# Six transformer layers on eight cores: a new order for the second half of a pass

### What does this kernel compute?

```python
def attn_layer(x, Wqkv, qs, ksc, Wo):
    b, n, _ = x.shape
    qkv = x @ Wqkv
    q, k, v = jnp.split(qkv, 3, -1)
    ...
    q = l2norm(q) * qs
    k = l2norm(k) * ksc
    ...
    q = q * cos * scale + rotate_half(q) * sin * scale
    inv = 1.0 / scale
    k = k * cos * inv + rotate_half(k) * sin * inv
    out = local_attention(q, k, v)
    out = out.transpose(0, 2, 1, 3).reshape(b, n, INNER)
    return out @ Wo
...
for i in range(DEPTH):
    x = attn_layer(shift_tokens(x), Wqkv[i], q_scale[i], k_scale[i], Wo[i]) + x
    x = ffn_layer(shift_tokens(x), ln_g[i], ln_b[i], W1[i], b1[i], W2[i], b2[i]) + x
```

### What was edited?

The projections, their squares, sums and rotations go in pairs on every engine. In the middle passes, mixes 1 and 2 follow each other: mix 1 goes to the two `p_turn` banks, mixes 0, 2 and 3 to the score banks. The attend's groups 2 and 3 stand together at the end of the pass, behind the last sums of squares and the last windows. ScalarE, VectorE and GpSimd get orders that match. The steps ahead of pass 1 keep their order. No instruction is added to or taken from the arithmetic; the waits of a mix change with its banks.

```diff
@@ -1211,7 +1211,7 @@
 
         def mix_bank(it, v, odd):
 
-            return p_turn[:, odd, :] if it == ITEMS - 1 and v % 2 else p_score[odd]
+            return p_turn[:, odd, :] if it and v == 1 or it == ITEMS - 1 and v == 3 else p_score[odd]
 
         def mix_from(it, w):
             return mix_bank(it, w // 2, w % 2).rearrange("p (w h n) -> p h w n", w=2, n=WINDOW)
@@ -1343,22 +1343,11 @@
                     for queries in range(2):
                         make_next_tables(layer_of(n), queries)
                 if n < ITEMS:
-                    add_halves(n, 0)
-                    add_halves(n, 1)
-                    rotate(n, 0)
-                    rotate(n, 1)
-                    add_halves(n, 2)
-                    add_halves(n, 3)
-                    rotate(n, 2)
-                    add_halves(n, 4)
-                    rotate(n, 3)
-                    rotate(n, 4)
-                    add_halves(n, 5)
-                    rotate(n, 5)
-                    add_halves(n, 6)
-                    rotate(n, 6)
-                    add_halves(n, 7)
-                    rotate(n, 7)
+                    for m in range(0, PROJ, 2):
+                        add_halves(n, m)
+                        add_halves(n, m + 1)
+                        rotate(n, m)
+                        rotate(n, m + 1)
                 if prepares(it):
 
                     pool.wait_ge(laid, PROJ * (n + 1))
@@ -1568,33 +1557,31 @@
                 if attends:
                     copy_mix(it, 0)
                 if makes:
+                    copy_windows(n, 0)
+                    copy_windows(n, 1)
                     square(n, 0)
                     square(n, 1)
-                    copy_windows(n, 0)
-                    copy_windows(n, 1)
                 if attends:
                     copy_mix(it, 2)
-                if makes:
-                    square(n, 2)
-                    invert_norms(n, 0)
-                    square(n, 3)
-                if attends:
                     copy_mix(it, 4)
                 if makes:
-                    square(n, 4)
-                if attends:
-                    copy_mix(it, 6)
+                    invert_norms(n, 0)
+                    square(n, 2)
+                    square(n, 3)
                 if prepares(it):
                     take_next_products(layer_of(it) + 1, 0)
+                if attends:
+                    copy_mix(it, 6)
                 if makes:
+                    invert_norms(n, 1)
+                    square(n, 4)
                     square(n, 5)
-                    invert_norms(n, 1)
                     pair_queries(n, 0)
+                    pair_queries(n, 1)
+                    invert_norms(n, 2)
                     square(n, 6)
-                    pair_queries(n, 1)
+                    square(n, 7)
                     copy_windows(n, 2)
-                    square(n, 7)
-                    invert_norms(n, 2)
                 if prepares(it):
                     round_next_weights(layer_of(it) + 1, 0)
                 if makes:
@@ -1807,25 +1794,26 @@
                     scale(n, 1)
                 if attends:
                     copy_mix(it, 3)
+                    copy_mix(it, 5)
                 if makes:
                     scale(n, 2)
+                    scale(n, 3)
                     lay(n, 0)
-                if attends:
-                    copy_mix(it, 5)
-                if makes:
-                    scale(n, 3)
                     lay(n, 1)
-                    scale(n, 4)
                 if attends:
                     copy_mix(it, 7)
                 if makes:
+                    scale(n, 4)
                     scale(n, 5)
                     lay(n, 2)
                     lay(n, 3)
                     scale(n, 6)
                     scale(n, 7)
-                    for m in range(4, PROJ):
-                        lay(n, m)
+                    lay(n, 4)
+                    lay(n, 5)
+                if makes:
+                    lay(n, 6)
+                    lay(n, 7)
 
         @block.tensor
         def _(pe):
@@ -1957,7 +1945,14 @@
 
             def mix(it, v):
 
-                mixes_copied = v - 1 if it == ITEMS - 1 else v
+                if it == 0:
+                    mixes_copied = v
+                elif it == ITEMS - 1:
+                    mixes_copied = v - 1
+                else:
+                    mixes_copied = (0, 0, 1, 3)[v]
+                if it and v == 1 and it + 1 < ITEMS:
+                    pe.wait_ge(xw_set, 3 * (it + 1) + 2)
                 if mixes_copied > 0:
                     pe.wait_ge(mixed_a, PAIRS_OF_WINDOWS * it + mixes_copied)
                     pe.wait_ge(mixed_v, PAIRS_OF_WINDOWS * it + mixes_copied)
@@ -2145,43 +2140,41 @@
                     project(n, 1)
                 if attends:
                     mix(it, 1)
+                    mix(it, 2)
                 if makes:
                     sum_squares(n, 0)
+                    sum_squares(n, 1)
                     project(n, 2)
-                    sum_squares(n, 1)
                     project(n, 3)
-                if attends:
-                    mix(it, 2)
+                if prepares(it):
+                    pe.wait_ge(mixed_a, PAIRS_OF_WINDOWS * it + 2)
+                    pe.wait_ge(mixed_v, PAIRS_OF_WINDOWS * it + 2)
+                    multiply_next_weights(layer_of(it + SEQS), 0)
+                if attends:
+                    mix(it, 3)
                 if makes:
+                    sum_squares(n, 2)
+                    sum_squares(n, 3)
                     project(n, 4)
-                    sum_squares(n, 2)
-                if attends:
-                    mix(it, 3)
-                if prepares(it):
-                    pe.wait_ge(xw_set, 3 * n + 2)
-                    multiply_next_weights(layer_of(it + SEQS), 0)
-                if makes:
                     project(n, 5)
-                    sum_squares(n, 3)
                 if attends:
                     attend(it, 0)
                 if makes:
+                    sum_squares(n, 4)
+                    sum_squares(n, 5)
                     project(n, 6)
-                    sum_squares(n, 4)
+                    project(n, 7)
                 if attends:
                     attend(it, 1)
                 if makes:
+                    sum_squares(n, 6)
+                    sum_squares(n, 7)
+                    pe.wait_ge(mixed_a, PAIRS_OF_WINDOWS * it + 2)
                     if prepares(it):
                         pe.wait_ge(vo_set, 4 * layer_of(it + SEQS) + 2)
                     turn_windows(n, 2)
-                    project(n, 7)
-                    sum_squares(n, 5)
                 if attends:
                     attend(it, 2)
-                if makes:
-                    sum_squares(n, 6)
-                    sum_squares(n, 7)
-                if attends:
                     attend(it, 3)
 
 def add_and_store(nc, x, tiles, out):
```

More of the change, by code:

```diff
@@ L1570, in _ @@
                 if makes:
+                    copy_windows(n, 0)
+                    copy_windows(n, 1)
                     square(n, 0)
                     square(n, 1)
-                    copy_windows(n, 0)
-                    copy_windows(n, 1)
                 if attends:
                     copy_mix(it, 2)
-                if makes:
-                    square(n, 2)
-                    invert_norms(n, 0)
-                    square(n, 3)
-                if attends:
                     copy_mix(it, 4)
                 if makes:
-                    square(n, 4)
+                    invert_norms(n, 0)
+                    square(n, 2)
+                    square(n, 3)
+                if prepares(it):
+                    take_next_products(layer_of(it) + 1, 0)
                 if attends:
                     copy_mix(it, 6)
-                if prepares(it):
-                    take_next_products(layer_of(it) + 1, 0)
                 if makes:
+                    invert_norms(n, 1)
+                    square(n, 4)
                     square(n, 5)
-                    invert_norms(n, 1)
                     pair_queries(n, 0)
+                    pair_queries(n, 1)
+                    invert_norms(n, 2)
                     square(n, 6)
-                    pair_queries(n, 1)
+                    square(n, 7)
                     copy_windows(n, 2)
-                    square(n, 7)
-                    invert_norms(n, 2)
                 if prepares(it):
@@ L2147, in _ @@
                     mix(it, 1)
+                    mix(it, 2)
                 if makes:
                     sum_squares(n, 0)
+                    sum_squares(n, 1)
                     project(n, 2)
-                    sum_squares(n, 1)
                     project(n, 3)
-                if attends:
-                    mix(it, 2)
-                if makes:
-                    project(n, 4)
-                    sum_squares(n, 2)
```

(11 more changed lines are left out.)

### Where does the old version spend its time?

One profiled execution on the slowest core, in us unless ns is written; L12 is line 12 of the kernel. 1 busy time (PEld: TensorE's weight loads), 2 busy tenths in 40 slices (PEclk: granted clock), 3 DMA queues, 4 the chain that ended last, 5 costly groups with the idle time before them and its releaser, 6 DMA issues. The chain is left out here.

```text
span 622.2 us, 14687 instructions; the slowest of 8 cores (602.2 to 622.2 us)
## 1 busy us (share of the span) xinstructions
PE 596.7 (96%) x5514; PEld 475.4 (76%) x5514; DVE 432.1 (69%) x867; ACT 372.7 (60%) x735; POOL 328.2 (53%) x314
## 2 busy tenths in 40 slices
PE   9999998996999999999999999999999999999987
PEld 7666675784778787888878888788887888878875
DVE  5777746678774966859668587686876857768632
ACT  4776756644654737667376574765846657465452
POOL 2720000056882953869538695385962958728310
PEclk9998999987899999999899999999989999899999
DMA  8300000035231044220442204422035220311300
GB/s 207 113 1 1 2 2 2 0 120 156 55 85 36 17 121 174 69 69 18 119 176 68 70 13 120 179 69 70 5 107 201 65 73 1 102 36 43 94 1 17
DMA packets 33061, 44.78 MB, mean 72 GB/s; under 512 B 5344, under 2 KB 31968, under 8 KB 32224
## 3 DMA queue, kind: packets, MB, share of 16 engines
q1 hardware_dynamic: 19168, 31.26, 17.5%
q10 hardware_dynamic: 13824, 12.59, 6.2%
HBM read 18.41 MB, written 0.26 MB: 30 GB/s over the span
## 5 line engine op out<-in xcount | busy, mean ns | idle before, releaser
L293 POOL TENSOR_TENSOR t_w_attn<-t_w_attn 128x256 f32<-128x256 f32 x96 | 79.2, 828 | 134.7 <-ACT t_w_attn L282 127.2
L298 POOL TENSOR_TENSOR t_attn_in<-t_v_attn 128x512 f32<-128x512 f32 x96 | 130.5, 1369 | 21.9 <-DVE f_laid_k L1637 13.3
L1987 PE MATMUL t_ps<-t_y_t,t_w_vo 128*128 128x256 f32 x384 | 102.0, 416 | 0.8 <-ACT t_y_t L1454 0.8
L1301 POOL TENSOR_TENSOR f_prob<-f_prob,f_rden 128x512 f32<-128x512 f32 x48 | 50.0, 1042 | 85.8 <-DVE f_rden L1659 85.8
L1987 PEld LDWEIGHTS t_ps<-t_y_t,t_w_vo 128*128 128x128 f32 x384 | 80.3, 210 | 14.5 <-ACT t_y_t L1454 1.4
L288 DVE TENSOR_TENSOR t_v_attn<-t_ps,t_straight 128x512 f32<-128x512 f32 x96 | 65.8, 685 | 34.9 <-ACT t_w_attn L282 22.1
L282 ACT ACTIVATE t_w_attn<-t_ps 128x512 f32<-128x512 f32 x96 | 57.1, 596 | 38.2 <-PE t_ps L277 35.5
L275 PE MATMUL t_ps<-t_xs_hi,t_wqk_hi 128*128 128x256 f32 x192 | 65.3, 340 | 2.8 <-issue 1.9
L289 DVE TENSOR_TENSOR t_v_attn<-t_ps,t_crossed 128x512 f32<-128x512 f32 x96 | 65.2, 679 | 0.0
L1885 PE MATMUL t_ps<-t_w_attn,t_head_ones 128*128 128x256 f32 x192 | 61.7, 416 | 0.0
L1637 DVE SCALAR_TENSOR_TENSOR f_laid_k<-f_rn,t_attn_in 128x512 f32<-128x512 f32 x48 | 40.9, 852 | 23.6 <-POOL t_attn_in L298 18.3
(11 more groups left out here) (192 smaller groups left out, 1246.0 us busy)
## 6 DMA issues: line engine op xcount, KB each, us to landing
t_raw<-w_layers SPq DMA_DIRECT2D x6, 2632.0 KB, 11.5
t_k_pairs<-f_laid_k SPq DMA_DIRECT2D x192, 64.0 KB, 2.2
t_q_pairs<-f_laid_q ACTq DMA_DIRECT2D x96, 128.0 KB, 2.4
t_w_attn<-w_attn SPq DMA_DIRECT2D x1, 576.0 KB, 5.1
t_trig<-consts SPq DMA_DIRECT2D x1, 512.0 KB, 6.9
t_attn_in<-x SPq DMA_DIRECT2D x2, 128.0 KB, 3.2
out<-stream SPq DMA_DIRECT2D x1, 256.0 KB, 2.3
t_w_attn<-w_attn SPq DMA_DIRECT2D x1, 196.0 KB, 3.2
```

Of the source, the lines that this page charges most:

```text
L293: nc.gpsimd.tensor_tensor(out=t.sqs[:, m % 2], in0=t.sq[:, m % 2, 0], in1=t.sq[:, m % 2, 1], op=ALU.add)\
L298: nc.gpsimd.tensor_tensor(out=t.rot[:, k % 3], in0=t.up[:, k % 2], in1=t.vp[:, k % 2, ::-1, :], op=ALU.add)\
L1987: last = nc.tensor.matmul(p_att, w_vo[:, layer_of(it) % 2, head, :], y_t[:, head, :], start=(head == 0), stop=(head == HEADS - 1))
```

### How long did it take before?

| | |
|---|---|
| time, median of 3 runs | 627.28 us (625.03 to 629.58) |
| the profiled execution's own time | 623.99 us |
| its span, slowest core | 622.2 us |
| spans of the 8 cores | 602.2 to 622.2 us |
| mean granted TensorE clock, cores 0 to 3 / 4 to 7 (median) | 0.991 / 0.959 |
| TensorE matmul busy | 596.7 us (96%) |
| VectorE busy | 432.1 us (69%) |
| ScalarE busy | 372.7 us (60%) |
| GpSimd busy | 328.2 us (53%) |
| GpSimd `rotate` (L298), `add_halves` (L293), mean of one | 1369 ns, 828 ns |
| VectorE `scale`, two instructions (L288, L289), mean of one | 685 ns, 679 ns |

### What was expected?

TensorE, busy 96% of the span, was taken to set the pace, so only waits between groups and the clock could change: 627.3 - 3.5 - 3 + 1 = 621.8 us, predicted as 622 us, range 613 to 633.

### Faster or slower?

New time over old: 1.0415, so slower.

The change made the kernel slower. On the chip of the first comparison the kernel before took 627.8 us (median of 4), the changed one 654.3 and 654.6 us; the ratio is 1.0415 (95% interval 1.037 to 1.0461). In some executions the cores of one die had a lower granted clock and the time was longer (two further ones of the changed kernel took 698.5 and 699.4 us at a clock of 0.84), and these count in no ratio, but they do count in the medians given for the kernel before. A ratio is therefore not exactly the quotient of two times given here. On a second chip, where all experiments ran, the kernel before took 612.3 us and the changed one 654.2 us: 1.0654 (1.059 to 1.0718). The changed kernel thus took the same time on both chips, and only the kernel before was slower on the first.

What follows compares the result with a forecast made beforehand.

Steps and rivals of the forecast that it cites:

- the gains of the sum: The two predicted savings on TensorE's path: 3.5 us from waits between groups and 3 us from an earlier residual add.
- later pairs are as tight as before: Second half of a pass: only the first pair of projections and sums stops waiting; later pairs get no new waits.
- The waits of the projections and sums: TensorE's second half of a pass: a third of 10.8 us of weight-load waits for VectorE and GpSimd goes, 3.5 us.
- The earlier residual add: Pass end, VectorE: lays over sooner, add up to 0.86 us earlier, up to 8.6 us over ten passes; counted 3 us.
- The clock: TensorE, where the change acts: denser work may lower the granted clock, already 0.94 there; 1 us lost.
- The strongest way to the other side: GpSimd needs 4.4 us per pair, TensorE 3.6: 0.8 us waits, up to 16 us net, 638 us; slower by over 1%: 0.21.

### Why was the prediction wrong?

The prediction was 622 us, a little faster, with a range of 613 to 633; the measured times were 654.3 and 654.6 us against 627.8 us. The experiments named below ran on another chip, where the changed kernel also took 654.2 us and the kernel before 612.3 to 612.7 us.

**The main cause.** ScalarE's new order puts the issue of the second pair of query copies (DMAs) ahead of the inversion and the squares of projections 6 and 7. That issue waits for the fourth lay, the last step of projection 3 on VectorE, so ScalarE stands still for 5.4 us, the squares come late, then GpSimd's half sums, and TensorE idles 2.62 us ahead of sums 6 and 7 in each of ten passes. With that one call moved behind the squares the kernel took 621.9 instead of 654.2 us, 32.3 of the 41.9 us, and the wait was 0.36 us. About 22.6 us of this are the wait and 9 us a lower clock behind it. The same issue moved ahead of the square of projection 6 in the old order, and nothing else changed, made the old kernel 3.1% slower. The kernel thus did not suffer mainly from the pairs or from the mixes over four banks.

Even without the hold it took 621.9 us against 612.7 us before, 1.7% more, so the gains of the sum, 6.5 us, did not come either. That 621.9 looks like the predicted 622 is chance: the prediction stood against 627.3 us.

**The step that failed** is that ScalarE's new order was not walked through. The prediction took it that "later pairs are as tight as before" and so put new waits there at nothing; the last pair of sums waited 2.62 us in each pass. ScalarE's part of the diff puts a DMA issue ahead of the two squares that this pair needs. ScalarE was busy for only 60% of the span before; but an engine that works in a fixed order and waits for its neighbour is late however idle it is. The check would have been short: for the issue, which lay it waits for, and when that lay ends compared with the squares behind it.

**The waits of the projections and sums, 3.5 us.** The prediction expected the first pair's waits to go, and counted a third of the waits of weight loads (6.9 us for the scaling on VectorE, 3.9 us for the half sums on GpSimd) as TensorE's time. The wait of the projections for VectorE did go, but for 0.9 us. It brought about 0.1 us a pass, 1 us in all: from the feed-forward output to the end of projection 3 the old kernel took 244.45 - 235.85 = 8.60 us, the one with the copies moved 248.28 - 238.82 - 0.97 = 8.49 us (0.97 is the second mix, which stands there only in the new order). Before the change the matmuls themselves stood idle for these causes for 0.9 us in the whole of core 1's trace. A weight load that waits while matmuls still run cost next to nothing here.

**The earlier residual add, 3 us.** The prediction expected the lays to be over when the attend ends, so that VectorE adds the residual up to 0.86 us earlier in each pass. It did come closer behind the attend: 0.43 us (270.96 against 270.53) after, where it had been 0.94 us (261.40 against 260.46) on the same core before. The lays were not over: the last one ended 0.5 us behind the attend, in the changed kernel (270.36 + 0.69 = 271.05) as with the copies moved (264.20 + 0.68 = 264.88, the attend over at 264.37). And the half microsecond won brought nothing. From the first scores to the feed-forward output, before (core 1):

```profile
260.46 0.40 PE L1922 MATMUL t_ps<-t_mask,t_ident_b 128*32 128x256 bf16 x8
...
274.91 1.46 PE L2134 MATMUL t_ps<-t_y_t,t_w 128*128 128x256 f32 x6
```

and after:

```profile
270.53 0.40 PE L1910 MATMUL t_ps<-t_mask,t_ident_b 128*32 128x256 bf16 x8
...
284.98 1.46 PE L2129 MATMUL t_ps<-t_y_t,t_w 128*128 128x256 f32 x6
```

Both are 14.45 us. TensorE has scores, a shift and, in this pass, a product of weights in its order ahead of the first matmul that needs the add. The transposes behind the softmax chain waited for GpSimd as long as before: 6.2 us in total on core 1 before, after, and with the copies moved. The 11.0 us that the prediction named were those of weight loads again.

**The clock, 1 us.** The sign of the cost was right, cause and size were not. The prediction feared that a denser TensorE loses clock. But TensorE did not get denser, it idled, and core 1's mean clock fell from 0.992 to 0.972: behind seven of its ten waits of 2.6 us the matmuls ran at 0.50 of full clock for a stretch, behind the other three at 1.00. With the copies moved they ran at 1.00 behind all ten. On the second chip the changed kernel had four passes with full clock behind the wait, 2.25 us longer than with the copies moved, and six with the lower one, 3.4 to 4.0 us longer: 1.5 us in each of six passes is 9 us. The Trainium skill, page "TensorE: Matmul & The Clock Gate", Part 1, says that "the default state is throttled, and activity releases the throttle"; the trace agrees with that direction, as from 200 us on core 1's clock fell only behind these waits.

**The strongest way to the other side** was priced at 638 us: GpSimd makes two half sums in a row, so TensorE waits 0.8 us at one or two pairs of a pass. It names the engine that the profile names as the releaser, but not the one that held it: GpSimd itself was idle for 2.2 us ahead of those half sums, so its speed could not give the 2.6 us. With the hold gone this case is what is left in part: the third pair of sums took 1.03 instead of 0.78 us (255.52 - 254.49), the last pair 1.22 instead of 0.87 us plus a wait of 0.36, together about 1 us a pass. There GpSimd needed 4.9 us from one pair to the next (253.71 to 258.61), not 4.4, as 0.69 us of it are a wait for VectorE's lay, and TensorE needed 4.5 us (251.02 to 255.52), as an attend group stands between those pairs and not a mix. With the sums spaced out on TensorE as well (and one attend group ahead of the last pair) a mean pass of core 1 took 38.56 instead of 39.07 us, where it had taken 37.86 before: half a microsecond of that is shown, and 0.7 us a pass stay open. The range ended at 633 us, below even this case's own 638 us, and no case had a DMA issue in it.

### What carries over to other kernels?

When a diff reorders several engines, walk each one's list for instructions that wait on another engine, DMA issues above all: here one issue on ScalarE, whose data was not there yet, kept all that stands behind it waiting for 5.4 us. Put it behind the work that others wait for. When the profile names a releaser, look whether that engine was idle too, and go on to who held it; and count idle time of matmuls, not of weight loads that wait beside running matmuls.

### What did the runs show of the hardware?

An idle time of 2.6 us of TensorE was followed by a stretch at a granted clock of 0.50 in some passes and of 1.00 in others of the same core, in one execution: seven of ten passes in one trace of the changed kernel, six of ten in another. A pass then took 2.25 us more than with the wait gone, or 3.4 to 4.0 us more. So a wait of one size has two prices here. With waits of 1.0 to 1.8 us in each pass (the issue moved ahead in the old order) the clock behind them fell in one pass of ten, to 0.66 behind a wait of 1.79 us, and core 1's mean clock was 0.991, against 0.972 and 0.975 with 2.6 us.

ScalarE stood still for 5.4 us (257.55 to 262.94 us): 3.9 us until VectorE's lay, which the DMA to be issued copies, ended at 261.42 us, and 1.5 us from there to its next work. The profile puts all of it down to "issue" and none to VectorE.
